# Four edits in the tail of a graph, attention and MLP kernel: halves in the last MLP layer, digits in the hits' table, a later row addition, earlier sums of squares

## What was changed

- The last unit's sums of squares lie between the two halves of its attention, on ScalarE and GpSimd its squares go half by half, and VectorE adds each half when that half of attention is done.
- The table that a hit is multiplied by holds the order and the digit's place value in one integer, so the digit is cut out by one bitwise operation; the multiplication by places and the test for no hit go, and ScalarE copies the opcodes.
- GpSimd adds the last unit's rows after the slots' rows are known, not when the parcels are ready. 18 idle turns instead of 22 stand ahead of the sending.
- The last MLP layer, its turn, the rounding, the marks and the wait of the scatters go by two halves; the first half stands between the main products of the layer before.

```diff
...
-        code = adj_t[:, 1, :].rearrange("p (t g) -> p t g", g=NIBBLES)
-        feats = gnn_w_sb[:].rearrange("p e d -> p (e d)")[:, 0:NF * TILES].rearrange("p (f t) -> p f t", f=NF)
+        code = adj_t[:, 1, :].bitcast(I32).rearrange("p (t g) -> p t g", g=NIBBLES)
+        feats = gnn_w_sb[:].rearrange("p e d -> p (e d)")[:, 0:NF * TILES].bitcast(I32).rearrange("p (t f) -> p t f", f=NF)
+        order, digits = (xn_all[:, TILES - 1, i * NIBBLES * NIB:(i + 1) * NIBBLES * NIB] for i in (0, 1))
...
+        LAST_T = MAIN[(HID + 1) % 2][2:]
...
+            pool.iota(order, [[0, NIBBLES], [-1, NIB]], base=NIB, channel_multiplier=0,
+                      allow_small_or_imprecise_dtypes=True)
             for g in range(NIBBLES):
-                pool.memset(places[:, g:g + 1], float(NIB ** g))
-            pool.iota(iota_down[:], [[0, NIBBLES], [-1, NIB]], base=NIB, channel_multiplier=0,
-                      allow_small_or_imprecise_dtypes=True)
+                pool.iota(digits[:, g * NIB:(g + 1) * NIB], [[NIB ** g, NIB]], base=0, channel_multiplier=0,
+                          allow_small_or_imprecise_dtypes=True)
             pool.iota(iota_up[:], [[1, NIB]], base=0, channel_multiplier=0,
                       allow_small_or_imprecise_dtypes=True).then_inc(consts_ready, 1)
+            pool.wait_ge(consts_ready, 3)
+            pool.tensor_scalar(order, order, float(2 * TILE_STEP), None, ALU.mult).then_inc(consts_ready, 1)
+            pool.wait_ge(consts_ready, 4)
+            pool.tensor_tensor(iota_down[:], order, digits, ALU.add).then_inc(consts_ready, 1)
...
-            def low_relations(k):
-                for b in range(UB):
+            def low_relations(k, halves=range(UB)):
+                for b in halves:
...
-                low_relations(k)
-                pair_squares(k)
+                if final == UNITS - 1:
+                    low_relations(k, (0,))
+                    pair_squares(k)
+                    low_relations(k, (1,))
...
-            pool.wait_ge(feats_step, 5)
+            pool.wait_ge(feats_step, 2)
+            pool.wait_ge(opcodes_ready, 1)
             pool.memset(results, 0.0)
             pool.memset(rows_f[:, :, TILES:ROOM], 0.0)
             pool.memset(f_rows, 0.0).then_inc(zeroed, 1)
-            pool.wait_ge(parcels_ready, 2)
+            pool.wait_ge(rows_known, 1)
             add_rows(UNITS - 1)
 
             def row_at(s):
                 return bass.IndirectOffsetOnAxis(ap=slot_row[:, s:s + 1], axis=0)
 
-            pool.wait_ge(rows_known, 1)
             pool.wait_ge(base_stored, 16 * UNITS)
             for s in range(SLOTS):
                 pool.indirect_dma_start(slot_cols[:, s, :], None, out_cols, row_at(s),
                                         bounds_check=ROWS - 1, oob_is_err=False).then_inc(cols_gathered, 16)
-            pool.wait_ge(marks_ready, 1)
             for s in range(SLOTS):
+                if s % HALF == 0:
+                    pool.wait_ge(marks_ready, s // HALF + 1)
...
-                    act.activation(rel_sq[:, b], rel_32[:, b], ACT.Square).then_inc(sq_ready, 1)
+                    square_half(b)
+
+            def square_half(b):
+                act.activation(rel_sq[:, b], rel_32[:, b], ACT.Square).then_inc(sq_ready, 1)
...
+                if final == UNITS - 1:
+                    square_half(0)
+                    high_relations(k, 1)
+                    square_half(1)
+                    move_v(k, 1)
+                    root_norm(k)
+                    scale_rows(3, k - 1)
+                    return
...
+            def opcodes(some, units):
+                act.wait_ge(ln_rows[3], units)
+                act.copy(sent_of[:, 1, some], xn_all[:, some, OPCODE_COL]).then_inc(opcodes_ready, 1)
...
-                act.wait_ge(last_done, j + 1)
-                act.activation(last_sb, psum[:, LAST, 0:CW], ACT.Identity, bias=b_out[:, 0:1]).then_inc(last_ready, 1)
+                for h in range(2):
+                    some = half_rows(h)
+                    act.wait_ge(last_done, 2 * j + h + 1)
+                    act.activation(last_sb[some], psum[some, LAST, 0:CW], ACT.Identity, bias=b_out[some, 0:1]).then_inc(last_ready, 1)
...
+            opcodes(slice(EARLY, TILES), UNITS)
...
-                for b in range(UB):
-                    attend(k, b)
-                sum_squares(k)
+                attend(k, 0)
+                if final == UNITS - 1:
+                    sum_squares(k)
+                attend(k, 1)
...
-                    main(2)
-                    main(3)
-
-                for c in range(CHUNKS):
-                    pe.wait_ge(hid_ready[c], RELUS * (j + 1))
-                    pe.matmul(psum[quadrant(c), LAST, 0:CW], w6_m[:], hid[HID % 2][c],
-                              start=True, stop=False, skip_group_check=True)
-                pe.wait_ge(hid_r_ready, RELUS * (j + 1))
-                pe.matmul(psum[:, LAST, 0:CW], w6_r[:], hid_r[HID % 2], start=False, stop=True,
-                          skip_group_check=True).then_inc(last_done, 1)
-                pe.wait_ge(last_ready, j + 1)
-                for s in range(HALF):
-                    mm = pe.transpose(psum[:, FT, s * P:(s + 1) * P], last_sb[:, s * P:(s + 1) * P], ident[:])
-                mm.then_inc(last_turned, 1)
+                    if l < HID:
+                        main(2)
+                        main(3)
+
+                def last_main(h):
+                    for c in (2 * h, 2 * h + 1):
+                        pe.wait_ge(hid_ready[c], RELUS * (j + 1))
+                        pe.matmul(psum[quadrant(c), LAST, 0:CW], w6_m[:], hid[HID % 2][c],
+                                  start=True, stop=False, skip_group_check=True)
+
+                def last_rest(h):
+                    pe.wait_ge(hid_r_ready, RELUS * (j + 1))
+                    pe.matmul(psum[half_rows(h), LAST, 0:CW], w6_r[:, half_rows(h)], hid_r[HID % 2], start=False, stop=True,
+                              skip_group_check=True).then_inc(last_done, 1)
+
+                def last_turn(h):
+                    pe.wait_ge(last_ready, 2 * j + h + 1)
+                    stand_alone(pe, "pe")
+                    some, wide = half_rows(h), P // 2
+                    for s in range(HALF):
+                        mm = pe.transpose(psum[:, LAST_T[h], s * wide:(s + 1) * wide], last_sb[some, s * P:(s + 1) * P],
+                                          ident[some, some])
+                    mm.then_inc(last_turned, 1)
+
+                last_main(0)
+                main(2)
+                last_rest(0)
+                main(3)
+                last_turn(0)
+                last_main(1)
+                last_rest(1)
+                last_turn(1)
...
-            idle_turns(SS, 22)
+            idle_turns(SS, 18)
...
+                    if isinstance(k, int) and k == UNITS - 1:
+                        dve.wait_ge(att_done, UB * k + b + 1)
...
-            def by_tile(some):
-                return feats[:, 0:NIBBLES, some].rearrange("p f t -> p t f")
-
-            def decode(some, nth):
-
-                dve.tensor_scalar(by_tile(some), code[:, some], -1.0, float(NIB), ALU.mult, ALU.add).then_inc(feats_step, 1)
+            def decode(some):
+
+                dve.tensor_scalar(feats[:, some, 0:NIBBLES], code[:, some], TILE_STEP - 1, None,
+                                  ALU.bitwise_and).then_inc(feats_step, 1)
+
+            def encode(some, nth):
+
                 dve.wait_ge(feats_step, nth)
-                dve.scalar_tensor_tensor(out=by_tile(some), in0=code[:, some], scalar=0.0, in1=by_tile(some),
-                                         op0=ALU.is_gt, op1=ALU.mult).then_inc(feats_step, 1)
-                dve.tensor_copy(sent_of[:, 1, some], xn_col(OPCODE_COL, some)).then_inc(feats_step, 1)
-
-            def encode(some, nth):
-
-                dve.wait_ge(feats_step, nth)
-                dve.tensor_tensor(by_tile(some), by_tile(some),
-                                  places[:].unsqueeze(1).to_broadcast([P, some.stop - some.start, NIBBLES]),
-                                  ALU.mult).then_inc(feats_step, 1)
-                dve.wait_ge(feats_step, nth + 2)
-                dve.wait_ge(ids_ready, 1)
-                dve.tensor_reduce(sent_of[:, 0, some], feats[:, :, some].rearrange("p f t -> p t f"),
-                                  AX.X, ALU.add).then_inc(feats_step, 1)
+                dve.wait_ge(zeroed, 1)
+                dve.tensor_reduce(sent_of[:, 0, some], feats[:, some], AX.X, ALU.add).then_inc(feats_step, 1)
...
-            def mark_slots():
-
-                dve.wait_ge(clip_step, 2)
-                shape = [P, SLOTS, N_POS_USED, NIB]
-                dve.tensor_tensor(slot_marks.rearrange("p s (a i) -> p s a i", a=N_POS_USED),
-                                  found[:].rearrange("p a s -> p s a").unsqueeze(3).to_broadcast(shape),
+            def mark_slots(h):
+
+                dve.wait_ge(clip_step, 2 * h + 2)
```

(101 more changed lines are left out.)

## The program it belongs to

```python
x = x + gnn(layernorm(x), adj)            # adj @ x @ W + bias, 32 batches of 256 x 256
x = x + ffn_fp8(layernorm(x))             # values rounded to fp8, 256 x 256 weight
x = x + attention(layernorm(x), adj)      # rel = adj.T * (q @ k.T); rel / norm(rel); rel @ v
xn = layernorm(x)
# the last layer, on rows of xn:
mask = (xn[..., 0] >= 0.5) & (xn[..., 1] >= 0.5)
a_lo, a_hi, b_lo, b_hi = (argmax(xn[..., c:c + 16] > 0.5) for c in (64, 80, 96, 112))
h = x_ge(a_lo, a_hi, b_lo, b_hi, xn[..., 29])     # 8 positions x 160, two are used
for i in range(7):
    h = h @ W[i].T + b[i];  h = relu(h) if i < 6 else h
res = clip(round(h[..., 0:2, 2]), 0, 15)
out = xn.at[..., 128:160].add(2 * one_hot(res) * mask)
x = x + out
```

## Where the time went without the edit

| | before |
|---|---|
| time, median of 3 runs | 457.64 us (457.34 to 457.75) |
| the profiled execution | 457.35 us, span 455.6 us |
| TensorE busy, granted clock | 415.1 us (91%), 0.970 |
| VectorE busy | 391.0 us (86%) |
| ScalarE busy | 321.9 us (71%) |
| GpSimd busy | 263.9 us (58%) |
| chain that ended last | TensorE 59%, VectorE 23%, issue 8%, ScalarE 4%, GpSimd 3% |

### Its profile

The page is one execution under the profiler, slowest core; times in us unless marked ns, Lnnn a source line. Parts: engine busy times, 40 slices in busy tenths (PEclk is TensorE's granted clock), DMA queues, the critical chain, the costliest instruction groups (busy, mean ns, idle before and its releaser), DMA issues.

```text
span 455.6 us, 9547 instructions
## 1 busy us (share of the span) xinstructions
PE 415.1 (91%) x2742; PEld 363.9 (80%) x2742; DVE 391.0 (86%) x1108; ACT 321.9 (71%) x791; POOL 263.9 (58%) x267
## 2 busy tenths in 40 slices
PE   8989999999966989999999999999999999487990
PEld 7878787878865888999999999999999989474540
DVE  4889999999889797899999999999999889886740
ACT  2387878777734367889888898889888987435840
POOL 3424242333201656999999999999999544715105
PEclk9999999999999899999999999999999999879995
DMA  7887000000000000011101110011101111101000
GB/s 250 312 243 221 0 0 0 0 0 0 1 0 1 1 1 3 0 46 46 46 0 46 46 46 20 26 46 46 41 5 46 47 47 46 46 3 50 5 1 12
DMA packets 19509, 20.47 MB, mean 45 GB/s; under 512 B 872, under 2 KB 19360, under 8 KB 19360
## 3 DMA queue, kind: packets, MB, share of 16 engines
q1 hardware_dynamic: 18416, 19.38, 12.9%
q10 hardware_dynamic: 688, 0.66, 0.5%
q0 software_dynamic: 384, 0.19, 0.3%
HBM read 11.74 MB, written 8.49 MB: 44 GB/s over the span
## 4 chain that ended last, share of the span: by engine, by line
PE 59%; DVE 23%; issue 8%; ACT 4%; POOL 3%; DVEq 2%; DMA 1%; SPq 0%; POOLq 0%; ACTq 0%
PE psum L997 9%; PE psum L963 9%; PE psum L973 9%; PE psum L984 9%; DVE stats L1200 5%; DVE amax_u L1345 4%; DVE x_all L1337 4%; PE psum L945 3%; PE psum L926 3%; PE psum L1007 2%; PE psum L858 2%; PE psum L841 2%; PE psum L1088 2%; PE psum L920 2%; PE psum L870 2%
## 5 line engine op out<-in xcount | busy, mean ns | idle before, releaser
L428 POOL TENSOR_TENSOR x_all<-x_all,q_rows 128x1024 f32 (+1 forms) x16 | 37.7, 2354 | 77.9 <-DVE buf_w L1224 39.1
L483 POOL TENSOR_TENSOR rel_low<-buf_r,rel_high 128x256 fp32r<-128x256 f32 x64 | 59.4, 950 | 28.7 <-ACT rel_high L683 27.7
L567 ACT ACTIVATE xn_all<-x_all,nmean (+1 forms) x120 | 59.6, 498 | 6.2 <-ACT nmean L662 2.8
L578 ACT ACTIVATE xn_all<-x_all,shift,rstd (+1 forms) x120 | 62.2, 593 | 2.0 <-DVE shift L1264 1.2
L469 POOL TENSOR_TENSOR x_all<-x_all,xn_all (+1 forms) x32 | 45.9, 1456 | 14.7 <-DVE v_high L1746 12.6
L1200 DVE BATCH_NORM_STATS2 stats<-x_all 128x6 f32 (+1 forms) x128 | 44.6, 408 | 1.7 <-DMA x_all<-in_x 1.2
L461 POOL TENSOR_TENSOR q_rows<-buf_t,buf_m 128x512 bf16<-128x512 f32 x30 | 40.0, 1355 | 9.5 <-DVE buf_t L1423 9.5
L675 ACT CAST qk_t_high<-psum 128x512 fp32r<-128x512 f32 x32 | 18.5, 578 | 20.7 <-PE psum L963 20.7
L655 ACT ACTIVATE buf_n<-x_all,shift,rstd 128x256 f32 (+1 forms) x60 | 32.7, 594 | 0.0
L858 PE MATMUL psum<-adj_t,buf_w 128*128 128x256 f32 x128 | 29.6, 384 | 3.1 <-DVE buf_w L1224 3.1
L858 PE MATMUL psum<-adj_t,buf_n 128*128 128x256 f32 x128 | 29.7, 385 | 1.8 <-DVE buf_n L1224 1.5
(11 more groups left out here) (229 smaller groups left out, 1266.4 us busy)
## 6 DMA issues: line engine op xcount, KB each, us to landing
out<-x_all SPq DMA_DIRECT2D x16, 512.0 KB, 2.9
x_all<-in_x SPq DMA_DIRECT2D x15, 512.0 KB, 4.3
mlp_sb<-in_mlp SPq DMA_DIRECT2D x1, 1255.5 KB, 8.6
x_all<-in_x SPq DMA_DIRECT2D x2, 256.0 KB, 3.4
adj_t<-in_adj_turned ACTq DMA_DIRECT2D x1, 256.0 KB, 3.4
gnn_w_sb<-in_gnn_w ACTq DMA_DIRECT2D x1, 256.0 KB, 4.4
ffn_w_sb<-in_ffn_w SPq DMA_DIRECT2D x1, 256.0 KB, 7.8
q_t<-in_wv_turned SPq DMA_DIRECT2D x1, 256.0 KB, 8.0
```

The lines of the kernel that those rows point to most:

```text
L483: ins = pool.tensor_tensor(rel_t[1][:, b, m], rel_32[:, b, m], rel_t[0][:, b, m].bitcast(F32), ALU.subtract)
L567: ins = act.activation(xn_all[:, UT * k + i, :], x_all[:, UT * k + i, :], ACT.Square, bias=nmean[:, i:i + 1], accum_out=squares[:, i:i + 1])
L578: ins = act.activation(xn_all[:, UT * k + i, :], x_all[:, UT * k + i, :], ACT.Identity, scale=rstd[:, n, i:i + 1], bias=shift[:, n, i:i + 1])
```

## Measured

New time over old: 0.9909, so faster.

| | before | after |
|---|---|---|
| time, median | 457.64 us (457.34 to 457.86, 5 runs) | 454.07 us (452.23 to 454.24, 5 runs) |
| ratio, 95% interval | | 0.9909 [0.9892, 0.9927] |
| the profiled execution | 457.35 us, span 455.6 us | 453.53 us, span 451.8 us |
| TensorE busy, granted clock | 415.1 us, 0.970 | 415.3 us, 0.978 |

A forecast was written before the change was run, and what follows sets the result against it. Behind the last unit's attention work was taken as serial, each wait removed shortening the end. Terms of 0.5, 0.6, 0.6 and 1.9 us sum to 3.6 us; 3.4 us was taken, so 454.2 us, range 453.2 to 455.7.

The forecast's parts named there:

- Last layer: Last MLP layer to scatters: first half's marks ready near 443.3 instead of 445.2, second half's before three scatters are out; 1.9 us.
- Sums of squares: Behind the last unit's attention: only some 0.9 us of additions stays behind, though attention ends later; gain 0.5 us.
- Routing: In the routing: three VectorE operations of about 0.2 us each go, four fewer idle turns let TensorE follow; 0.6 us.
- Row addition: At the parcels: GpSimd's row addition, moved behind the routing, no longer delays an operation on 6 elements; 0.6 us.
- The way to a slower end: At the MLP's start: four fewer idle turns leave TensorE's clock low, about 465 us; chance of slower 0.05.

## Looking back

### Why the prediction was right

The time fell from 457.64 to 454.07 us, and 3.62 us of the 3.8 us between the two profiles lie behind the start of the last unit's relations (its product of queries and keys), in four stretches. The main cause is the last MLP layer by halves: with that alone put back, the way from the last hidden layer's 32-column products to the first scatter was 8.47 us as before, where the change had 7.06. The other three are the sums of squares inside attention (0.72 us), the shorter routing (0.68 us) and the row addition moved off the unpacking, where VectorE takes the sent rows apart (0.81 us). The forecast of 454.2 us named these four, but its terms were mis-sized: 1.9, 0.5, 0.6 and 0.6 us forecast, 1.41, 0.72, 0.68 and 0.81 measured. The first was 0.5 us too large and the other three together 0.5 us too small, so that the sum of 3.6 us fits is partly luck.

- **Last layer, 1.9 us forecast, 1.41 measured.** The mechanism was right: six scatters are a serial tail (9.54 us before, 9.55 after), and the second half's marks, ready at 444.38, are hidden behind three scatters, since the fourth starts at 446.19. The mis-sized term is what the first half costs: the forecast let it delay the last main product by 1.2 us and showed no working; half of what the whole layer's products take (1.54 and 0.86 us) is 1.2. From the 32-column products to that product's end the trace shows 2.75 us before (437.59 to 440.34) and 4.71 after (435.19 to 439.90), so 1.96 us. The half's main products took half, 0.77 us. The remainder's product for half of the output columns took 0.79 us, where the whole one had taken 0.86: both stream the same 384 columns. Each of the two main products behind an inserted one also began with a longer pair of passes, 0.55 us instead of 0.34 to 0.36, together 0.40 us. From the last main product's end to the first scatter 2.35 us pass instead of 5.72, and these 3.37 us less the 1.96 are the 1.41.
- **Sums of squares, 0.5 us forecast, 0.72 measured.** The mechanism held: only half of the additions stays behind attention (0.91 us instead of 1.72; the eight records are four additions and the reading of their sums), and attention ends later. The forecast let it end 1.4 us later; by the traces it was 1.28 us, from 8.93 us behind the relations' start to 10.21. With the old order alone put back the additions ended 11.85 us behind the relations, against 11.15 with the change and 11.87 before.
- **Routing, 0.6 us forecast, 0.68 measured, but not for the reason given.** The forecast let the three VectorE operations that went set the gain, and the idle turns, cut by 0.9 us, follow. VectorE gained more, 1.06 us from the scan that numbers the rows to the products that form the parcels (7.37 us to 6.31): some 0.7 us from the operations and some 0.4 us from an idle gap behind the digits' sum, 0.45 us before and 0.08 after, whose cause no run shows. So the turns held the sending. Four of them less are 8 passes, which at the higher clock follow each other after 0.112 us: 0.89 us, as forecast. But 13 passes went by at the lower clock, 0.213 us apart, where the kernel before had 11, and that took 0.20 us back. That the stretch came so near to 0.6 us is luck. With 22 turns in the changed kernel the parcels lay ready at 405.37 and TensorE turned on until 407.88. So without the cut in the turns the digits would have given next to nothing. The old digits with 18 turns were not run.
- **Row addition, 0.6 us forecast, 0.81 measured.** The step held: GpSimd's addition over the unpacking made an operation on 6 elements take 0.95 us, and behind the unpacking it left it at 0.17, which is 0.78 of the 0.81. With the addition put back and 10 turns, so that the two had to meet, it took 0.95 us again, against 0.17 with 10 turns alone. With the addition put back and 18 turns they did not meet, because the turns took 6.80 us in that execution, and the operation stayed at 0.17; the contention costs only where the two lie over each other. The Trainium skill says in "GPSIMD Engine Reference", section "Specifications", that GpSimd shares its SBUF interfaces with VectorE and contends with VectorE instructions that have two SBUF inputs. The traces agree: the slow operation adds two inputs that both lie in SBUF, and took 0.95 us beside the addition and 0.17 without it.
- **The way to a slower end.** The forecast gave 0.05 to a clock that is at its lower level when the MLP starts. With 18 turns it did not come: TensorE had no gap from the counting to the transposes, and the clock was at 1.00 from 405.63 us on. With 10 turns it did come: TensorE waited 1.42 us for the parcels, the granted clock fell to 0.50, the lower of its two levels (1.2 GHz), and the kernel took 456.3 us. The forecast's mechanism, too few turns to bring the clock up, is not what that trace shows; it had come up and fell behind the gap. Whether the gap or the smaller number of turns brought the fall, no run parted. Nor was the size right: 4.8 us in that profile, not 11, since the clock rose again within the first hidden layer.

What is not explained by the change: the 0.18 us ahead of the relations. Over eight profiles their start moved between 382.36 and 383.66 us, and idle turns well ahead of it, 24 passes behind the graph stage, took from 4.02 to 5.29 us. In the tail the same 36 passes took 5.53, 5.74, 5.75 and 6.80 us in four kernels, with 11, 13, 13 and 24 of them at the lower clock. The Trainium skill says in "TensorE: Matmul & The Clock Gate", section "What's actually happening", that the number of slow matmuls differs between runs of the same kernel; these four counts agree with it, though they are from four kernels. Such swings are as large as one of the four terms, so the terms are taken from stretches of the traces and not from whole times.

### What to carry to other kernels

Where a serial tail of small transfers ends a kernel, bring the first transfers forward by a half; price each of the half's matmuls by the columns that it streams, not by the outputs that it leaves out, and add what the inserted products cost their neighbours. Where two engines arrive at a meeting point together, speeding one gives nothing until the other is cut too: look for what stands beside the chain within a few tenths of a microsecond. Take the price of a pass from the distance of two starts at a known clock, not from the difference of two runs. Matmuls that only keep the clock up can be cut as far as the data that TensorE waits for allow; beyond that measure first, since here the cut that left TensorE idle for 1.42 us cost more than the turns did.

### What the runs showed of the hardware that was not expected

- VectorE's operation on 6 elements did not slow down in proportion beside GpSimd: it ended with GpSimd's addition, at 411.40 us against 411.38 before, and at 408.88 against 408.85 with 10 turns. In both it had begun 1.93 to 1.94 us behind the addition's start, so these two do not tell a wait from a fixed price. The trace of the kernel before does: VectorE's product of two 128x4 tiles in SBUF took 0.16 us the 15 times that no addition or subtraction of GpSimd ran beside it, and 0.26 to 0.72 us the 15 times that it began within one of GpSimd's subtractions. It was the shorter the later it began, and each time it ended 0.02 us behind the subtraction. So VectorE's operation waits until GpSimd's instruction is done. Three of the 30:

```profile
121.50 0.16 DVE L1264 TENSOR_TENSOR shift<-nmean,rstd 128x4 f32<-128x4 f32 x1
...
345.35 0.70 DVE L1264 TENSOR_TENSOR shift<-nmean,rstd 128x4 f32<-128x4 f32 x1
...
374.00 0.26 DVE L1264 TENSOR_TENSOR shift<-nmean,rstd 128x4 f32<-128x4 f32 x1
```

- Behind a gap of 1.42 us on TensorE (404.20 to 405.62) the granted clock fell from 1.00 to 0.50, and was at 0.50 from 408.21 until 419.00 us. Behind a gap of 0.84 us, with 10 turns and the row addition at the parcels, it fell to 0.50 too and was back at 1.00 from 412.00 us.
- The remainder's product, two passes of 384 columns each, took 0.79 us with 64 output columns and 0.86 us with 128.
